# A three-layer interaction kernel: block 0's spread input made by TensorE, and the last 64-row tile stacked with its low part

### What does this kernel compute?

```python
def _cin(x, Ws, bs):            # x: (2048, 39, 16), L = 128
    h, outs = x, []
    for i, (W, b) in enumerate(zip(Ws, bs)):
        Wr = W.reshape(39, h.shape[1], 128)
        z = jnp.einsum('bfd,bgd->bfgd', x, h)
        cur = relu(jnp.einsum('bfgd,fgl->bld', z, Wr) + b[None, :, None])
        if i != 2:
            h, direct = cur[:, :64], cur[:, 64:]
        else:
            direct = cur
        outs.append(direct)
    return jnp.concatenate(outs, axis=1).sum(-1)
```

### What does the change do?

Block 0's x_bc isn't loaded. VectorE builds selection matrices (picks) from a 39-row identity, TensorE multiplies each with the 39 rows of x (20 plain fp32 matmuls) and ScalarE copies the results from PSUM to x_bc. The order of loads at the start is altered: x_pairs of block 0 first, W1, then W2 without waiting for block 0's L0; the splitting of W2 moves into L1 of block 0. In tile 19 of L1 and L2 the 64 rows stand twice (x_bc and h hold them in both halves of the partitions); the low part is written over the high part in partitions 0 to 63 of z_h, and the high part stays in the other 64, with the weight rows there twice, so that two matmuls (w_h and w_l on the stacked operand) replace three; both are issued where the low matmul was. The slot kinds are reordered, with 9 plain tiles as before, 14 P and 5 V slots a block as before. LATE goes from 2 to 1, and some ScalarE and VectorE steps move by one slot.

```diff
-L1_PRODUCTS = [("V",), ("P",), ("P",), ("P", "P"), ("V",), ("F", "P"), ("P", "F")]
-L0_PRODUCTS = [("V",), ("P",), ("P", "F")]
-L2A_PRODUCTS = [("P",), ("V",), ("P", "F"), ("P",), ("F", "P")]
+L1_PRODUCTS = [("V",), ("P",), ("P", "P"), ("F", "P"), ("V",), ("F", "P"), ("P",)]
+L0_PRODUCTS = [("P",), ("V",), ("P", "F")]
+L2A_PRODUCTS = [("P",), ("V",), ("F", "P"), ("P",), ("F", "P")]
 L2B_PRODUCTS = [("V",), ("P", "P")]
 PLACES = 3
 ZH_RING = 6
...
 NA_TILES = 2 * sum(len(kinds) for kinds in L2A_PRODUCTS)
 NA = NA_TILES // GROUP
 
-RELU_L1 = 4
-RELU_L2 = 5
+RELU_L1 = 5
+RELU_L2 = 4
 RELU_L0 = 6
 X_F_AT = 8
-SUM_AFTER = 8
-
-LATE = 2
+SUM_AFTER = 9
+
+LATE = 1
 PAIR_ROWS = 59
 
...
         at_a = at_b - T0 * L
         stage0 = stage[0:P0, at_a:at_b].rearrange("p (t l) -> p t l", l=L)
         stage0_b = stage[0:P0, at_b:at_1].rearrange("p (t l) -> p t l", l=L)
+
+        picks = stage[0:F, 0:T1 * L].rearrange("p (t l) -> p t l", l=L)
+        x_rows = stage[0:F, T1 * L:T1 * L + NCOL]
+        eye = stage[0:F, T1 * L + NCOL:T1 * L + NCOL + 2 * F + 1]
         staged = (stage0, stage[:, at_1:at_2].rearrange("p (t l) -> p t l", l=L),
                   stage[:, at_2:T1 * NCOL].rearrange("p (t l) -> p t l", l=L))
 
...
         w0_summed, w_high, w_low = sem("w0_summed"), sem("w_high"), sem("w_low")
...
         def k_rows(s, t):
             return 128 if s.layer else P0
 
+        def stacked(s, t):
+
+            return s.layer > 0 and t == T1 - 1
+
 
         def lay_out(queue, b, par):
 
             cols = x_t[:, bass.ds(b * NCOL, NCOL)]
-            for to, rows in ((x_halves[bass.ds(b, 1), 0, :, :], cols[0:F:2, :]),
-                             (x_halves[bass.ds(b, 1), 1, 0:T1 - 1, :], cols[1:F:2, :]),
-                             (x_halves[bass.ds(b, 1), 1, T1 - 1:T1, :], cols[F - 1:F, :]),
-                             (x_pairs[bass.ds(b, 1), 0:F, :], cols),
-                             (x_pairs[bass.ds(b, 1), F:PAIR_ROWS, :], cols[0:PAIR_ROWS - F, :])):
+            pairs = ((x_pairs[bass.ds(b, 1), 0:F, :], cols),
+                     (x_pairs[bass.ds(b, 1), F:PAIR_ROWS, :], cols[0:PAIR_ROWS - F, :]))
+            halves = ((x_halves[bass.ds(b, 1), 0, :, :], cols[0:F:2, :]),
+                      (x_halves[bass.ds(b, 1), 1, 0:T1 - 1, :], cols[1:F:2, :]),
+                      (x_halves[bass.ds(b, 1), 1, T1 - 1:T1, :], cols[F - 1:F, :]))
+            for to, rows in pairs if isinstance(b, int) and b == 0 else pairs + halves:
                 queue.dma_start(to[0], rows).then_inc(laid_out[par], 16)
 
...
         def load_w(queue, n):
 
+
             w, done = [None, w1_d, w2_d][n], [None, w1_loaded, w2_loaded][n]
             for to, at in enumerate((0, 3, 2, 1)):
-                queue.dma_start(staged[n][QUARTER * to:QUARTER * (to + 1), :, :],
-                                w[QUARTER * at:QUARTER * (at + 1), :, :]).then_inc(done, 16)
+                queue.dma_start(staged[n][QUARTER * to:QUARTER * (to + 1), 0:T1 - 1, :],
+                                w[QUARTER * at:QUARTER * (at + 1), 0:T1 - 1, :]).then_inc(done, 16)
+            for half in range(2):
+                queue.dma_start(staged[n][H * half:H * half + H, T1 - 1:, :], w[0:H, T1 - 1:, :]).then_inc(done, 16)
 
         def sp_period(sp, p):
             first, last = p.known and p.v == 0, p.known and p.v == NBLK - 1
             more = not p.known or p.v + 2 < NBLK
             if first:
+                sp.wait_ge(x_spread, T1)
                 for g in range(NGROUP):
                     if weights_in(g):
                         sp.wait_ge(w_low, weights_in(g))
...
                 for b in (2, 3):
                     lay_out(sp, b, b % 2)
             if more:
-                sp.wait_ge(laid_out[p.par], layouts(p.half + 1))
+                sp.wait_ge(laid_out[p.par], layouts(p.half + 1, p.par))
             if not p.known or p.v + LAYOUT_AHEAD < NBLK:
                 lay_out(sp, p.v + LAYOUT_AHEAD, p.par)
             if not first and not last:
...
 
         @block.sync
         def _(sp):
+            sp.dma_start(eye, eye_d[0:F, :]).then_inc(eye_loaded, 16)
+            sp.dma_start(x_rows, x_t[:, 0:NCOL]).then_inc(x_rows_loaded, 16)
             lay_out(sp, 0, 0)
-            sp.wait_ge(laid_out[0], layouts(0))
-            load_x(sp, 0, 0, 0)
+            sp.wait_ge(laid_out[0], layouts(0, 0))
+            load_x_pairs(sp, 0)
             sp.wait_ge(w0_laid_out, 32 * KS)
             for n, to in enumerate((stage0, stage0_b)):
                 sp.dma_start(to, w0_rows[n].rearrange("f (j t) l -> (f j) t l", j=KS)).then_inc(w0_loaded, 16)
-            load_x_pairs(sp, 0)
             load_w(sp, 1)
             lay_out(sp, 1, 1)
-            for g in range(1, NGROUP):
-                load_x(sp, 0, 0, g)
-            sp.wait_ge(laid_out[1], layouts(0))
+            load_w(sp, 2)
+            sp.wait_ge(laid_out[1], layouts(0, 1))
             first = Period(0, 0, 0)
             sp.wait_ge(z_made, upto(first, last_of(first, 0, 0)))
             load_x_pairs(sp, 1)
-            load_w(sp, 2)
             for v in range(2):
                 sp_period(sp, Period(v, 0, v))
             with sp.Fori(1, NBLK // 2 - 2) as i:
...
                 return m
             slot = s.high
             pe.wait_ge(zh_made, upto(p, pos, SPLIT))
+            m = None
             for j, t in enumerate(s.tiles):
+                if stacked(s, t):
+                    continue
                 k, w = k_rows(s, t), SPLIT_TILES[s.layer].index(t)
                 for part in (w_h, w_l):
                     m = nc.tensor.matmul(a[:, :], part[s.layer][0:k, w, :], z_h[0:k, slot, j, :],
...
                 pe.wait_ge(zl_pool, upto(p, pos, POOLS))
             for j, t in enumerate(s.tiles):
                 k, w = k_rows(s, t), SPLIT_TILES[s.layer].index(t)
+                if stacked(s, t):
+                    nc.tensor.matmul(a[:, :], w_h[s.layer][:, w, :], z_h[:, s.high, j, :], start=False, stop=False)
+                    m = nc.tensor.matmul(a[:, :], w_l[s.layer][:, w, :], z_h[:, s.high, j, :], start=False, stop=stop)
+                    continue
                 m = nc.tensor.matmul(a[:, :], w_h[s.layer][0:k, w, :], z_l[0:k, slot, j, :],
                                      start=False, stop=stop and t == s.tiles[-1])
             m.then_inc(contracted, done)
...
                 catch_up(0 if s.kind == "F" else LATE, pos)
             catch_up(0, len(p.slots) - 1)
 
+        spread_banks = (acc[1], h2[0], h2[1], h1)
+
         @block.tensor
         def _(pe):
+            pe.wait_ge(picks_made, 1)
+            pe.wait_ge(x_rows_loaded, 16)
+            for t in range(T1):
+                if t >= len(spread_banks):
+                    pe.wait_ge(x_spread_copied, t - len(spread_banks) + 1)
+                nc.tensor.matmul(spread_banks[t % len(spread_banks)][:, :], picks[:, t, :], x_rows, start=True,
+                                 stop=True).then_inc(x_spread, 1)
             pe.wait_ge(w_high, 1)
             pe.wait_ge(w_low, 1)
             for v in range(2):
...
             if n == 0:
                 act.wait_ge(w0_summed, 1)
             else:
-                act.wait_ge([w1_loaded, w2_loaded][n - 1], 64)
+                act.wait_ge([w1_loaded, w2_loaded][n - 1], 96)
             for to, tiles in ((w_f[n], WHOLE_TILES[n]), (w_h[n], SPLIT_TILES[n])):
                 at = 0
                 for lo, hi in runs(tiles):
...
                     act_relu_l0(act, p, 0)
                 if first and pos == end[1, 0]:
                     act_relu_l1(act, p)
+                if first and pos == end[0, 0] + 5:
+                    act_split_w(act, 2)
+                if first and pos == end[1, 0] - 2:
                     act_copy_x_f(act, 1)
-                if first and pos == end[0, 1]:
-                    act_split_w(act, 2)
                 if not first and not last and pos == X_F_AT:
                     act_copy_x_f(act, p.v + 1)
                 if not first and pos == min(end[1, 0] + RELU_L1, min(n for n, s in enumerate(p.slots) if s.layer == 2 and s.ahead == 0) - 1):
...
                     act.dma_start(w0_rows[n, :, j:KS * T0:KS, :], w[j * F:(j + 1) * F, :, :]).then_inc(w0_laid_out, 16)
             for n, b_d in enumerate((b0_d, b1_d, b2_d)):
                 act.dma_start(bias[:, n:n + 1], b_d.rearrange("(p a) -> p a", a=1)).then_inc(bias_loaded, 16)
-            act_copy_x_f(act, 0)
-            act_split_w(act, 0)
+            for t in range(T1):
+                act.wait_ge(x_spread, t + 1)
+                nc.scalar.activation(x_bc[:, 0, t, :], spread_banks[t % len(spread_banks)][:, :],
+                                     ACT.Copy).then_inc(x_spread_copied, 1)
+                if t == T1 // 2:
+                    act_copy_x_f(act, 0)
+                if t == T1 - 4:
+                    act_split_w(act, 0)
             for v in range(2):
                 act_period(act, Period(v, 0, v))
```

(47 more changed lines are left out.)

### What did one profiled run look like?

One profiled execution on the slowest core, in us unless ns is written; L12 is line 12 of the kernel. 1 busy time (PEld: TensorE's weight loads), 2 busy tenths in 40 slices (PEclk: granted clock), 3 DMA queues, 4 the chain that ended last, 5 costly groups with the idle time before them and its releaser, 6 DMA issues.

```text
span 2313.4 us, 36128 instructions
## 1 busy us (share of the span) xinstructions
PE 2238.5 (97%) x8448; PEld 1579.7 (68%) x8448; DVE 2145.2 (93%) x1480; ACT 1575.1 (68%) x1740; POOL 2127.7 (92%) x900
## 2 busy tenths in 40 slices
PE   3799999999999999999999999999999999999998
PEld 2477677677677667677767777776776777776775
DVE  3799999999999999999999999999999999999997
ACT  3576776677677677676677667767776776776775
POOL 2699999999999999999999999999999999999997
PEclk9999999999999999999999999999999999999999
DMA  9899998787887887877877877878878878878870
GB/s 212 197 236 228 209 223 215 204 220 206 208 221 202 209 224 200 214 217 204 219 210 210 212 212 207 215 206 211 215 210 206 220 205 206 218 206 211 214 197 2
DMA packets 104696, 477.87 MB, mean 207 GB/s; under 512 B 40344, under 2 KB 41982, under 8 KB 55976
## 3 DMA queue, kind: packets, MB, share of 16 engines
q1 hardware_dynamic: 102532, 476.85, 80.5%
q10 hardware_dynamic: 2148, 0.84, 0.1%
HBM read 475.50 MB, written 15.91 MB: 212 GB/s over the span
## 4 chain that ended last, share of the span: by engine, by line
PE 42%; POOL 16%; DVE 14%; issue 13%; ACT 10%; DMA 2%; DVEq 1%; SPq 1%; POOLq 0%; ACTq 0%
PE acc L406 21%; POOL z_l L616 16%; PE acc L420 12%; PE acc L398 9%; DVE z L606 9%; ACT z_h L499 7%; DVE z_psum L606 3%; ACT h L513 2%; DVE z_l L616 1%; DVE y_sum L636 1%; DMA x_g<-x_pairs 1%; DMA x_pairs<-in_x_t 1%; ACT h L504 1%; ACT direct L517 0%; SPq L284 0%
## 5 line engine op out<-in xcount | busy, mean ns | idle before, releaser
L616 POOL TENSOR_TENSOR z_l<-z,z_h 128x1024 fp32r<-128x1024 f32 (+1 forms) x896 | 2127.5, 2410 | 181.4 <-ACT z_h L499 179.4
L499 ACT ACTIVATE z_h<-z 128x1024 fp32r<-128x1024 f32 (+1 forms) x896 | 935.7, 1058 | 640.3 <-DVE z L606 627.1
L606 DVE TENSOR_TENSOR z<-x_bc,h 128x2048 f32<-128x2048 f32 (+1 forms) x640 | 1176.3, 1854 | 43.7 <-POOL z_l L616 29.5
L406 PE MATMUL acc<-z_h,w_h 128*128 128x512 f32 (+1 forms) x2432 | 973.7, 400 | 64.3 <-ACT z_h L499 60.5
L406 PE MATMUL acc<-z_h,w_l 128*128 128x512 f32 (+1 forms) x2432 | 963.6, 396 | 0.0
L420 PE MATMUL acc<-z_l,w_h 128*128 128x512 f32 (+1 forms) x2432 | 865.7, 450 | 4.2 <-POOL z_l L616 1.7
L420 PEld LDWEIGHTS acc<-z_l,w_h 128*128 128x128 f32 (+1 forms) x2432 | 453.0, 188 | 260.4 <-issue 144.7
L406 PEld LDWEIGHTS acc<-z_h,w_h 128*128 128x128 f32 (+1 forms) x2432 | 458.5, 189 | 209.4 <-issue 52.0
L398 PE MATMUL acc<-z,w_f 128*128 128x512 f32 (+1 forms) x1152 | 546.4, 592 | 3.1 <-DVE z L606 3.1
L406 PEld LDWEIGHTS acc<-z_h,w_l 128*128 128x128 f32 (+1 forms) x2432 | 459.1, 189 | 105.2
L616 DVE TENSOR_TENSOR z_l<-z_psum,z_h 128x1024 fp32r<-128x1024 f32 (+1 forms) x320 | 390.7, 1221 | 37.4 <-ACT z_h L499 33.7
(11 more groups left out here) (11 smaller groups left out, 59.7 us busy)
## 6 DMA issues: line engine op xcount, KB each, us to landing
x_bc<-x_halves SPq DMA_DIRECT2D x640, 256.0 KB, 10.3
x_bc<-x_halves SPq DMA_DIRECT2D x320, 512.0 KB, 13.8
x_g<-x_pairs SPq DMA_DIRECT2D x64, 1638.0 KB
x_f<-x_pairs SPq DMA_DIRECT2D x64, 234.0 KB
x_pairs<-in_x_t SPq DMA_DIRECT2D x64, 78.0 KB
x_halves<-in_x_t SPq DMA_DIRECT2D x64, 40.0 KB
x_pairs<-in_x_t SPq DMA_DIRECT2D x64, 40.0 KB
x_bc<-in_W SPq DMA_DIRECT2D x8, 320.0 KB, 23.7
```

Of the source, the lines that this page charges most:

```text
L406: m = nc.tensor.matmul(a[:, :], part[s.layer][0:k, w, :], z_h[0:k, slot, j, :], start=t == 0 and part is w_h, stop=False)
L499: nc.scalar.activation(z_h[0:r, slot, 0:n, :], z_of(s)[0:r, 0:n, :], ACT.Copy).then_inc(zh_made, 1)
L606: nc.vector.tensor_tensor(out, in0, in1, ALU.mult).then_inc(z_made, len(mine))
L616: engine.tensor_tensor(z_l[0:r, lo, 0:n, :], z_of(s)[0:r, 0:n, :], z_h[0:r, hi, 0:n, :], ALU.subtract).then_inc(done, 1)
```

### What were the times without the change?

| | before |
|---|---|
| time, median of 3 | 2314.52 us (2312.45 to 2318.1) |
| profiled execution, its time and span | 2315.24 us, 2313.4 us |
| TensorE matmul busy | 2238.5 us (97%) |
| VectorE busy | 2145.2 us (93%) |
| GpSimd busy | 2127.7 us (92%) |
| ScalarE busy | 1575.1 us (68%) |

### What was expected?

TensorE was taken as nearly full, with GpSimd and VectorE also within 5% of the 35.04 us period. From 2314.5 us, 22 us came off for the steady state and 15 us for the start: 2277 us, range 2260 to 2295.

### Faster or slower?

The edit saved 1.7% of the run time.

The kernel after took 2276.02 us (median of 4 runs, 2275.78 to 2276.35), the kernel before 2313.67 us beside it; the ratio is 0.9834, with a 95% interval of 0.9817 to 0.9851. The profiled span is 2274.1 us against 2313.4 us.

A forecast was written before the change was run, and what follows sets the result against it.

The forecast's parts named there:

- Step 1 of the forecast: Steady state: two low matmuls fewer a block save TensorE 0.47 us, 0.35 reaching the period; 62 x 0.35 = 22 us.
- The floor: TensorE's work a block in the steady state: 26.6 + 7.7 = 34.3 us before, falling to 33.9 us after.
- the 0.7 us of small waits: TensorE's small waits in each steady-state period of 35.04 us, about 0.7 us before the change.
- Step 2: Start of the kernel: first real matmul some 3 us sooner and waits for loads gone, 15 us in all.
- the 12 us of load waits: Start: block 0's L1 waits for x_bc, block 1's 8.5 us x_g wait and most of W2's go; within the 15 us.
- The 8.5 us wait for x_g: Start: the wait for x_g of block 1, 8.5 us in the kernel before, goes.
- The way to the other side: Steady state: GpSimd becomes the bound, period 35.4 us, 22 us lost against 15 won, 2322 us; slower by over 0.3%: 0.04.

### Why was the prediction right in its number and wrong in its reasons?

The forecast was 2277 us and the kernel took 2276 us. Two errors cancelled: 22 us of gain forecast in the steady state were 40 us, and 15 us forecast at the start were a loss.

**The main cause of the gain.** The whole gain comes from LATE going from 2 to 1 (TensorE's low matmuls follow one slot behind instead of two) together with the three constants that put the relus of L1 and L2 and the sum one slot elsewhere. With these four constants alone the kernel before took 2268.7 us, ratio 0.9806 (0.9789 to 0.9822). They leave TensorE with next to no waits: it is busy for 1000.00 of 1000 us (993.55 before), at a period of 34.33 us, against 35.04 us before, with as many matmuls as before. The new order of plain and split slots on top gave 2263.9 us; that these 5 us are theirs is not shown, as the two were timed on different occasions and their intervals overlap.

**LATE 1 and the moved steps need each other.** "Steps" are the three constants, "kinds" the order of plain and split slots. LATE 1 alone took 2333.8 us (1.0084); the steps and new kinds with LATE 2 took 2341.2 us (1.0119); LATE 1 with the new kinds and the old steps took 2390.1 us (1.0329). Behind it is a ring of waits. A relu waits in ScalarE's order for TensorE's last low matmul of the layer; behind the relu stand the roundings that GpSimd needs; and TensorE needs GpSimd's low parts. With LATE 1 alone the relu of L1 still waited 0.18 us and then stood, with its 2 us, ahead of a due rounding; GpSimd waited 59.9 us in 1000 for roundings, and TensorE's weight loads 46.2 us for GpSimd. With this relu one slot later as well, these waits were 26.7 and 13.4 us and TensorE's time was all but full. With LATE 2 and the moved steps it was the relu of L2 that came too soon: in the kernel after with LATE 2 alone put back (2348.8 us) ScalarE stood 2.4 us a block waiting for L2's sum, and TensorE 1.3 us for ScalarE. That these waits are the whole difference is argued from their places and sizes. Which of the three steps matters most was not tried, nor the steps with LATE 2 and the old kinds.

**Step 1 of the forecast: TensorE's work sets the period, so two matmuls fewer bring 0.35 of their 0.47 us.** The floor was right: the spacings of 0.23 and 0.43 us gave 34.3 us, and the kernels without waits ran at 34.25 and 34.33 us. The step that failed was to turn less work into less period. Taking the stacking back out of the kernel after, two matmuls a block more, gave 2270.2 us and not more than 2276; putting the stacking alone on the kernel with new kinds, LATE 1 and moved steps raised the median from 2263.9 to 2269.9 us, where single runs overlap, and the period from 34.25 to 34.36 us. The stacked pair belongs to the low part and waits for GpSimd, whose slot has become two subtractions of 1.30 us in place of one of 2.40 us. In the kernel after, TensorE's weight loads waited 45.2 us for low parts in 1700 us, in the one without stacking 10.1 us. The stacked tile also has both its matmuls later, where the low matmul was; which of the two makes the waits was not tried apart. TensorE has 0.5 us of waits a block again (34.38 less 33.9 us of work), which is all of the 0.47 us and a little more. I had seen this side only in its extreme form, a period of 35.4 us; the true size is 0.1 us the other way, a period of 34.38 us with the stacking and 34.28 us without. The share of LATE 1 and the steps in the sum was nothing but a reason for taking 0.35 instead of 0.47; it was the term that mattered, and the 0.7 us of small waits that I named without pursuing were the whole prize.

**Step 2: the start wins 15 us.** The 15 us were some 3 us of a sooner first real matmul and some 12 us of waits for loads. In truth the new start lost some 6 us: without stacking, the new start took 2270.2 us and the old one 2263.9 us. I took a spread matmul at 0.86 us (two instructions of 0.43 us) with a slow stretch only at first, so that the spreads end near 30 us. They took 1.71 us each to the last; ScalarE copied the last one at 38.84 us and the first real matmul came at 40.52 instead of 32.90 us. With 4 spreads in place of 20 (and block 0's values wrong) it came at 29.58 us, the 3 us sooner that I forecast, and the time fell by 9 us, to 2267.2 us. The same kernel with the old start took 2269.9 us (2267.0 to 2274.7). So even without the delay the new start is worth some 3 us by the medians, at most 8, and the 12 us of load waits weren't there to be won. The 8.5 us wait for x_g did go, but VectorE's 5.70 us splitting of W2, moved into L1 of block 0, held TensorE for 4.5 us in its place. Without stacking, the pauses of over 1 us between TensorE's matmuls, behind the first real one and up to 150 us, sum to 16.8 us with the old start and 15.1 us with the new: 1.7 us won, against a first real matmul 7.5 us later (32.99 and 40.52 us).

**The way to the other side** (GpSimd becomes the bound, with 22 us lost) didn't come about: GpSimd is busy 33.4 of 34.38 us. Its mechanism, TensorE waiting for low parts, is there, at 0.1 us a block. The range of 2260 to 2295 us held, more by luck than by reason.

### What carries over to other kernels?

When three engines are over 90% busy and a fourth (here ScalarE, 68%) stands between them in a ring of waits, less work on the fullest one need not shorten the period; look at which in-order queue holds a step that waits, and what due work stands behind it. Constants that place such steps (the lag of a second pass, the place of a drain) are best tried together: each alone may be a loss and both a gain. A change with several parts is worth taking apart even when its total is as forecast: here two of its three parts, the stacking and the new start, cost some 6 us each.

### What did the runs show of the hardware?

The spread matmuls (39 rows, 512 columns, plain fp32, two instructions each) started every 0.85 us for 34 us, with TensorE busy nearly throughout; a plain instruction of 128 rows in the steady state takes 0.43 us, half of that. The window of the spreads in the kernel after:

```profile
4.00:39.00 35.00, 34.49 (x40) 13.15 (x40) 6.20 (x7) 14.11 (x24) 0.00 (x0) 1.00 0.79 181
```

Right after them the first real matmuls went at 0.43 us a piece (from 41.09 to 41.51 us, say) where they take 0.23 us later. That is the lower of TensorE's two levels, 1.2 GHz, though the row's clock figure (the one ahead of the DMA share) is 1.00. That the spreads themselves ran at this level is read from the same halving; no run has such a spread at the full clock. The trace's first record of the clock is a rise to the full clock at 43.77 us, and there the spacings of the matmuls fall from 0.43 to 0.23 us (43.22 and 43.94 us); for the time ahead of it the trace has no record, and the row counts this as 1.00. In the kernel before, where TensorE stood idle until 32.90 us, the first record is such a rise at 37.41 us, with the same fall of the spacings. Before the first record of a trace it is thus the spacing of the matmuls that tells the clock.

The Trainium skill, page "TensorE: Matmul & The Clock Gate", Part 1, says that sustained matmul activity releases the clock to 2.4 GHz, which the 34 us of spreads in this start don't bear out: the clock rose only behind the first real matmuls. The same part warns that the trace's clock events can be unreliable; here those there are agree with the spacings. Whether the few rows are the reason, or that the spreads are plain fp32, was not tried.
